# Reordered attention units, the shift FFN's first two groups ahead of its stage, and a shorter feature map

## The diff under test

Five things change. In the attention step, the value products go ahead of the third and fourth `max_scores`, which then stand directly in front of the picks; VectorE's statistics stand behind two reductions instead of three, and the splitting of the ternary weights is spread over three units. The setup and the first two groups of the shift FFN go into the last steps of the attention, each group waiting for its own four tiles. GpSimd's constants for the linear attention go into the last attention steps too. In the linear attention the bias of q and k has 1 added, so that phi = max(min(exp(y - 1), 1), y) with y one larger than before: the Relu of ScalarE is gone, and VectorE reads y in PSUM; the next projection into that bank waits for phi.

```diff
 # TensorE, attention step
                     if here:
                         scores(u, r)
-                    maximum(2)
                     if there(u - 2, UNITS):
                         values(u - 2, b, (r - 2) % RING)
+                    maximum(2)
                     maximum(3)
                     if here:
                         shift(u, b)
                         mask()
...
-                    if there(u - 2, UNITS):
-                        turn_sums(u - 2)
                     if b == 1 and there(w - 2):
                         out_project(w - 2, i)
+                    if there(u - 2, UNITS):
+                        turn_sums(u - 2)
+                    if isinstance(w, int):
+                        shift_ffn_ahead(w, b)
+            def shift_ffn_ahead(w, b):
+                if w == TILES and b == 0:
+                    pe.wait_ge(weights_in, 16 * len(loads))
+                    pe.wait_ge(exp_done, 2 * UNITS)
+                    turn_x2(0)
+                if w == TILES and b == 1:
+                    turn_x2(1)
+                if w == TILES + 1 and b == 0:
+                    pe.wait_ge(f_wk, 1)
+                    shift_ffn(0, 0)
+                if w == TILES + 1 and b == 1:
+                    shift_ffn(1, 1)
-            pe.wait_ge(x1_ready, TILES)
 # VectorE, attention step
-                        for g in range(G - 1):
-                            reduce_max(u + 1, 1 - b, g)
+                        reduce_max(u + 1, 1 - b, 0)
+                        reduce_max(u + 1, 1 - b, 1)
                     # fused_stats / residual_stats
+                    if c is not None and 2 * i + b:
+                        low_w4(c, 2 * i + b - 1)
                     if next_one:
-                        reduce_max(u + 1, 1 - b, G - 1)
-                    if b == 1 and c is not None:
-                        low_w4(c)
-                    if next_one:
+                        reduce_max(u + 1, 1 - b, 2)
+                        reduce_max(u + 1, 1 - b, 3)
                         read_max(u + 1, 1 - b)
...
+                    if b == 1 and there(w - 2):
+                        fuse(w - 2)
                     if there(u - 2, UNITS):
                         normalise(u - 2)
-                    if b == 1 and there(w - 2):
-                        fuse(w - 2)
+            def shift_ffn_ahead(w, b):
+                if w == TILES - 1 and b == 1:
+                    shift_weights()
+                if w == TILES and b == 1:
+                    mix(0, 0)
+                if w == TILES + 1 and b == 1:
+                    group2(0, 0)
+                if w == TILES + 2 and b == 0:
+                    group2(1, 1)
 # GpSimd
+            def shift_ffn_ahead(w, b):
+                if w == TILES - 1 and b == 0:
+                    linear_consts()
+                if w == TILES + 2:
+                    norm2(b, b)
 # linear attention: TensorE, ScalarE, VectorE
-                wait(pe, l_qread, t)
+                wait(pe, l_phi, t)
...
-                act.activation(relu3[k % 2][:], qk, ACT.Relu)
-                act.activation(ex3[k % 2][:], qk, ACT.Exp)
-                act.activation(va3[k % 2][:, :, 0:HD], ..., ACT.Copy).then_inc(l_qread, 1)
+                act.activation(va3[k % 2][:, :, 0:HD], ..., ACT.Copy)
+                act.activation(ex3[k % 2][:], qk, ACT.Exp, bias=minus[:, 0:1]).then_inc(l_qread, 1)
...
                 dve.scalar_tensor_tensor(out=phi[k % 4][:], in0=ex3[k % 2][:], scalar=1.0,
-                                         in1=relu3[k % 2][:], op0=ALU.min, op1=ALU.add).then_inc(l_phi, 1)
+                                         in1=QKV[:, 0:2 * P]..., op0=ALU.min, op1=ALU.max).then_inc(l_phi, 1)
```

More of the change, by code:

```diff
@@ L132, in windows @@
 def windows(eng, steps, chain=None, links=0):
-    for w, c in ((-2, None), (-1, None), (0, None), (1, None), (2, 0), (3, None)):
+    for w, c in ((-2, None), (-1, None), (0, None), (1, None), (2, 0), (3, 0)):
         steps(w, w % 2, c)
@@ L140, in windows @@
         steps(2 * n, 0, n - 1)
-        steps(2 * n + 1, 1, None)
+        steps(2 * n + 1, 1, n - 1)
     if chain:
         chain.after(TILES // 2 - 3, links)
-    for w, c in ((TILES - 2, PIECES - 2), (TILES - 1, PIECES - 1), (TILES, None), (TILES + 1, None), (TILES + 2, None)):
+    for w, c in ((TILES - 2, PIECES - 2), (TILES - 1, PIECES - 2), (TILES, PIECES - 1), (TILES + 1, PIECES - 1), (TILES + 2, None)):
         steps(w, w % 2, c)
@@ L278, in build @@
         fused = st("fused", [P, P])
+        st1 = st("st1", [P, 2, 6])
         mv = st("mv", [P, GT, 2])
@@ L313, in build @@
         xT3 = st("xT3", [P, P])
-        relu3 = [st(f"relu3{i}", [P, 2, P]) for i in range(2)]
         ex3 = [st(f"ex3{i}", [P, 2, P]) for i in range(2)]
@@ L466, in out_project @@
                 pe.matmul(Y, onT[2 * i + 1][:], wos[1][:], start=False, stop=True).then_inc(y_done, 1)
[L468 to L475, removed]
-                        if next_one:
[L477 to L482, removed]
-                    maximum(2)
-                    if there(u - 2, UNITS):
[L485 to L496, removed]
-                        turn_sums(u - 2)
-                    if b == 1 and there(w - 2):
-                        out_project(w - 2, i)
-            windows(pe, steps)
             K2, R2, V2, T2 = psum[0:4]
-            pe.wait_ge(weights_in, 16 * len(loads))
-            pe.wait_ge(x1_ready, TILES)
             def turn_x2(g):
@@ L531, in shift_ffn, with steps, maximum @@
                 mm.then_inc(f_v, 1)
[L533 to L536, removed]
+            def shift_ffn_ahead(w, b):
[10 more added lines that the diff above has]
+                    shift_ffn(1, 1)
+            def steps(w, i, c):
+                for b in range(2):
+                    u, r = 2 * w + b, 2 * i + b
+                    here, next_one = there(u, UNITS), there(u + 1, UNITS)
+                    def maximum(g):
+                        if next_one:
+                            max_scores(u + 1, (r + 1) % RING, g)
+                    maximum(0)
+                    maximum(1)
+                    if here:
+                        scores(u, r)
+                    if there(u - 2, UNITS):
+                        values(u - 2, b, (r - 2) % RING)
+                    maximum(2)
+                    maximum(3)
+                    if here:
+                        shift(u, b)
+                        mask()
+                    if there(u + 3, UNITS):
+                        project(u + 3, 1 - b)
+                    if next_one:
+                        turn_max(u + 1, 1 - b)
+                    if there(u - 3, UNITS):
+                        turn_back(u - 3, u + 2 if next_one else UNITS)
+                    if b == 1 and there(w - 2):
+                        out_project(w - 2, i)
+                    if there(u - 2, UNITS):
+                        turn_sums(u - 2)
+                    if isinstance(w, int):
+                        shift_ffn_ahead(w, b)
+            windows(pe, steps)
+            with pe.Fori(1, BATCH - 1) as n:
                 shift_ffn(2 * n, 0)
@@ L701, in groups @@
                 out_project3(TILES - 1)
-                pe.wait_ge(l_qread, TILES)
+                pe.wait_ge(l_phi, TILES)
                 pe.wait_ge(l_read, 3 * TILES)
@@ L767, in split_w4, with stage_x @@
                 act.activation(w4h[:, cols], w4[:, cols], ACT.Copy).then_inc(w4_high, 1)
+            def stage_x(g, turned, ready):
+                wait(act, turned, g)
+                if ready is f_xg:
+                    act.wait_ge(x1_ready, GT * (g + 1))
+                act.activation(xg[:].rearrange("p (t n) -> p t n", t=GT), X[:, bass.ds(GT * g, GT), :], ACT.Copy).then_inc(ready, 1)
+            def shift_ffn_ahead(w, b):
+                if w == TILES - 1 and b == 1:
+                    stage_x(0, f_tr, f_xg)
             def steps(w, i, c):
@@ L779, in steps @@
                         read_sums(u - 1)
-                    if b == 0 and c is not None:
+                    if i == 0 and b == 0 and c is not None:
                         act.wait_ge(w4_in, 16 * len(w4_loads))
                         split_w4(c)
+                    if isinstance(w, int):
+                        shift_ffn_ahead(w, b)
             for dst, src in w4_loads:
@@ L790, in _ @@
             own = Chain(act, act_own)
[L791 to L796, removed]
+            act.wait_ge(w4_ready, PIECES - 1)
             def read_xT2(g, h):
@@ L816, in group2 @@
                 act.activation(th[:], R2[:], ACT.Tanh, scale=0.5).then_inc(f_th, 1)
-            stage_x(0, f_tr, f_xg)
             read_xT2(0, 0)
@@ L853, in features @@
                 qk = QKV[:, 0:2 * P].rearrange("p (c n) -> p c n", c=2)
-                act.activation(relu3[k % 2][:], qk, ACT.Relu)
-                act.activation(ex3[k % 2][:], qk, ACT.Exp)
-                act.activation(va3[k % 2][:, :, 0:HD], QKV[:, 2 * P:3 * P].rearrange("p (h d) -> p h d", d=HD),
```

(125 more changed lines are left out.)

## The program it belongs to

```python
# block 1: window attention, twice ("local" and "global"), 16 heads of 8, windows of 128 tokens
qkv = (x @ proj) @ W_in.T + b_in
scores = q @ k.T / sqrt(8) + triu(ones, k=1)      # per head, added, not -inf
o = softmax(scores) @ v @ W_out.T + b_out
out1 = layernorm(w0 * local + w1 * global) * gamma + beta
# block 2: shift FFN (x_prev is x one token earlier)
r = sigmoid((mu_r * x + (1 - mu_r) * x_prev) @ W_r)
k = (mu_k * x + (1 - mu_k) * x_prev) @ W_k
out2 = r * (relu(k) ** 2 @ W_v)
# block 3: causal linear attention, 16 heads of 8
q, k = elu(x @ Wq.T + bq) + 1, elu(x @ Wk.T + bk) + 1;  v = x @ Wv.T + bv
num = q @ cumsum(k outer v);  den = q . cumsum(k)
out3 = (num / (den + 1e-6)) @ Wo.T + bo
# block 4: ternary FFN, 128 -> 512 -> 512 -> 512 -> 128
out4 = tlin(gelu(tlin(gelu(tlin(silu(tlin(x, w1)) * tlin(x, w2), h1)), h2)), w3)
```

## Baseline

| stage | about, us | PE busy there | what else |
|---|---|---|---|
| window attention | 25 to 757 | 97.8 of 100 us | DVE 76, ACT 82, POOL 58 |
| its last tiles, start of the shift FFN | 757 to 800 | 24.5 of 40 us (760 to 800) | POOL 29.9 of 40 |
| shift FFN | 793 to 867 | 36.4 of 40 us (800 to 840) | POOL 33.3, DVE 36.5 of 40 |
| linear attention | 867 to 1215 | 87.3 of 100 us | DVE 97.1, POOL 82.6, ACT 47.3 |
| ternary FFN | 1215 to 1576 | 200 of 200 us | DVE 123, ACT 149 |

### Its profile

How to read it: one execution, slowest core, us unless ns; L and a number is a source line. 1 busy time by engine, 2 the same in 40 slices (tenths; PEclk the granted TensorE clock), 3 DMA queues, 4 the chain that set the end, 5 groups by cost and what they waited for, 6 DMA issues and landing times.

```text
span 1576.2 us, 44856 instructions
## 1 busy us (share of the span) xinstructions
PE 1431.8 (91%) x14426; PEld 1035.5 (66%) x14426; DVE 1176.2 (75%) x2997; ACT 1053.8 (67%) x2347; POOL 919.4 (58%) x1421
## 2 busy tenths in 40 slices
PE   2999999999999999999596888888887999999996
PEld 1677777777777777777364555555554788888885
DVE  2577777777777777777587799999998566665664
ACT  1788888888888888888264444444443777777774
POOL 0165555565556565656678688888885244444443
PEclk7799999999999999999799799999999999999999
DMA  8000000000000000000000000000000000000000
GB/s 235 7 9 5 7 5 7 5 7 5 7 5 7 5 7 5 7 5 5 1 1 0 0 1 0 0 0 0 0 1 1 1 14 13 7 13 13 13 13 21
DMA packets 31928, 18.03 MB, mean 11 GB/s; under 512 B 2704, under 2 KB 30480, under 8 KB 31888
## 3 DMA queue, kind: packets, MB, share of 16 engines
q1 hardware_dynamic: 29008, 14.18, 3.2%
q10 hardware_dynamic: 2880, 3.35, 0.7%
HBM read 13.33 MB, written 4.19 MB: 11 GB/s over the span
## 4 chain that ended last, share of the span: by engine, by line
PE 65%; DVE 15%; issue 7%; POOL 5%; SPq 2%; POOLq 2%; ACT 1%; DVEq 1%; DMA 0%; ACTq 0%
PE bank L635 20%; PE bank L404 9%; PE bank L445 8%; PE bank L416 8%; PE bank L425 5%; DVE bank L1206 4%; DVE prod L1197 4%; PE bank L389 3%; PE bank L434 3%; PE bank L391 2%; PE bank L390 2%; DVE kvl L1187 2%; POOL rs L1321 2%; POOLq L1370 1%; DVE mxT L1046 1%
## 5 line engine op out<-in xcount | busy, mean ns | idle before, releaser
L1040 DVE TENSOR_REDUCE m<-bank 128x4 f32<-128x512 f32 x512 | 340.6, 688 | 55.8 <-PE bank L404 49.9
L761 ACT ACTIVATE probs<-bank 128x1024 f32<-128x1024 f32 x256 | 248.1, 1021 | 62.7 <-PE bank L434 62.7
L1350 POOL TENSOR_TENSOR kx<-kT,cst 128x512 fp32r<-128x512 f32 x128 | 133.3, 1042 | 179.4 <-ACT kT L740 179.4
L404 PE MATMUL bank<-kx,qr 32*128 32x512 f32 x512 | 204.3, 510 | 17.7 <-DVE mxT L1046 15.8
L743 ACT ACTIVATE qx<-bank,bqs,cst 128x128 f32<-128x128 f32 x512 | 194.2, 478 | 0.0
L1451 POOL TENSOR_TENSOR hal<-gated,hah 128x512 fp32r<-128x512 f32 x64 | 82.1, 1293 | 170.1 <-ACT hah L926 169.9
L404 PEld LDWEIGHTS bank<-kx,qr 32*128 32x128 f32 x512 | 79.5, 184 | 145.2 <-DVE m L1040 106.8
L1415 POOL TENSOR_TENSOR kv<-va,phi 128x1152 f32<-128x1152 f32 x64 | 149.1, 2330 | 35.0 <-DVE phi L1181 35.0
L864 ACT ACTIVATE kvh<-kv 128x720 fp32r<-128x720 f32 x64 | 51.4, 803 | 172.2 <-POOL kv L1415 172.2
L416 PE MATMUL bank<-qx,kT 32*128 32x512 f32 x1024 | 159.8, 624 | 0.3 <-ACT probs L761 0.3
L935 ACT ACTIVATE hid<-bank,scol 128x512 f32<-128x512 f32 x128 | 88.4, 691 | 85.9 <-PE bank L635 85.7
(11 more groups left out here) (196 smaller groups left out, 3894.6 us busy)
## 6 DMA issues: line engine op xcount, KB each, us to landing
xTw<-in_xT SPq DMA_DIRECT2D x64, 64.0 KB, 1.8
X<-in_x SPq DMA_DIRECT2D x8, 512.0 KB, 10.6
out_y<-X SPq DMA_DIRECT2D x16, 256.0 KB, 2.3
w<-in_h1T ACTq DMA_DIRECT2D x1, 1024.0 KB, 10.0
w<-in_h2T ACTq DMA_DIRECT2D x1, 1024.0 KB, 13.1
cst<-in_cst SPq DMA_DIRECT2D x1, 392.0 KB, 3.3
w<-in_w3T ACTq DMA_DIRECT2D x1, 256.0 KB, 5.3
w<-in_w1T ACTq DMA_DIRECT2D x1, 256.0 KB, 6.0
```

Source lines behind the costliest of these rows:

```text
L404: pe.matmul(M[:, g % 2 * 512:(g % 2 + 1) * 512], qr[r][rows, :], kx[r][rows].rearrange("p j k -> p (j k)"), start=True, stop=True).then_in ...
L761: act.activation(probs[b][:, 2 * half:2 * half + 2].rearrange("p g j q -> p (g j q)"), S[:, half * 1024:(half + 1) * 1024], ACT.Exp).then_ ...
L1040: dve.tensor_reduce(m32[b][:, g, 0:J], M[:, g % 2 * 512:(g % 2 + 1) * 512].rearrange("p (j k) -> p j k", k=P), AX.X, ALU.max, negate=True) ...
L1350: pool.tensor_tensor(kx[r][:], kT[r][:].unsqueeze(1).to_broadcast([P, J, P]), cst[:, C_MK:C_MK + J].unsqueeze(2).to_broadcast([P, J, P]), ...
```

## Forecast, written ahead of the run

TensorE was taken to pace the attention, GpSimd the handover and, after the change, the linear attention's tile. Terms of 26, 7 and 25 us sum to 58 us less: 1516 us, range 1486 to 1547.

## On the chip

Change in run time: -1.2%.

The changed kernel takes 1556.09 us (median of four runs, 1550.88 to 1559.39) beside 1574.12 us before: a ratio of 0.9879, with a 95% interval of 0.9848 to 0.9910. That is faster by some 18 us, not by 58; the time lies above the predicted range.

What follows compares the result with a forecast made beforehand.

Steps and rivals of the forecast that it cites:

- a better order of TensorE's queue in the attention: Attention: value products earlier remove one changeover, 0.3 us a unit, less 0.1 us; net 0.2 us times 128, about 26 us.
- idle time of GpSimd in the handover: Behind the attention: moved constants fill GpSimd's 3.33 us idle before the first norm and gaps while last tiles drain; 7 us.
- a shorter ring in the linear attention: Linear attention: ring of outer products, rounding, ScalarE's reads and phi, about 5.2 us a tile, loses 0.4; about 25 us.
- the attention's term: Attention: 0.3 us a unit gained by TensorE's order, 0.1 us lost to later reductions; net 0.2 us, about 26 us.
- The later start itself: Attention: the last two reductions start about 1 us later, so the transpose of the maxima waits some 0.1 us a unit.
- a stalled transpose as the way to a slower kernel: Attention: later reductions stall the transpose 0.5 us every unit and phi gets no shorter: about 1593 us; slower had chance 0.04.
- The reason given for it: Attention: the reduction is done when the third maxima product comes, and one changeover (5.0 us in 100 us) goes.
- The reading of phi: Linear attention: phi, 1.06 us, looks held up by GpSimd's kvl in SBUF; one operand in PSUM should give 0.35 us.

## Afterwards

### Why the prediction was right in direction and wrong in size

The prediction was 1516 us, 58 us less, from three parts: 26 us from a better order of TensorE's queue in the attention, 7 us from idle time of GpSimd in the handover, 25 us from a shorter ring in the linear attention. Measured were 1556.09 us beside 1574.12.

**The main cause: a new wait took back all that the attention's new order gave.** The change also spreads the splitting of the ternary weights over three units, and puts the first part of it, the subtraction that needs ScalarE's rounded weights, between VectorE's second and third reduction of the maxima; before, it stood behind the fourth and did not wait. ScalarE rounds that piece at the end of its own step, late in the very unit in which VectorE now asks for it. VectorE stood for 1.39 us in every fourth unit, 43.4 us in all; the two reductions behind came late, TensorE's transpose of the maxima waited 1.01 us, and that unit took 6.48 us beside neighbours of 5.31 us. With the rounding moved one piece ahead, and nothing else, the kernel took 1522.88 us: the wait cost 33 us. The step that failed is the attention's term, net 0.2 us a unit or 26 us. It charged VectorE with the later start of the last two reductions alone (0.1 us a unit) and put the subtraction now in front of them at nothing, without a reason. The later start itself cost less than expected: with the new order alone the transpose waited for no reduction. The prediction did name a stalled transpose as the way to a slower kernel, but from the reductions' later start; the stall came from the wait for ScalarE.

**The order of TensorE's queue: right, and hidden.** The prediction gave 0.2 us a unit, 26 us. With the new order alone, on top of the kernel before, it took 1550.40 us beside 1577.21, 27 us less, and the mean unit went from 5.61 to 5.42 us. The reason given for it was half wrong. The third maxima product was to stop waiting for its reduction, and did: that wait fell from 14.9 to 1.0 us in 100 us. But no changeover ahead of the value products went; their weight loads waited longer, 12.9 us instead of 5.0. This costs nothing, since TensorE's matmul queue is busy with the scores in that time. What is gained is that the third product no longer stands alone between scores and value products, 0.22 to 0.50 us of the chain, and that two maxima products ahead of the picks take the 0.26 us that one took. That the size came out nearly as forecast is in part luck. That a weight load overlaps running matmuls only in other row groups is stated by the Trainium skill (TensorE: Matmul & The Clock Gate, "The mechanism" in the part on packing small matmuls). The trace after agrees in one place and not in another: the loads of the value products, which use all rows, wait 0.76 us and start at 411.28, when the scores are all but through (411.35); but a load of the projection that also uses all rows starts at 407.19, inside a product on all rows. So it is not shown that this rule holds up the value products' loads.

**The handover: mis-sized.** 7 us were credited for filling GpSimd's idle time. From the value products of unit 122, near the end of the attention, to the start of the linear attention the changed kernel takes 123.8 us; the kernel with the old attention and handover takes 126.5 us. With the wait for the rounding gone it is 123.7 us, beside 125.5 us with the order alone. So the new handover gave 2 to 3 us. GpSimd's 11 us of constants moved in front of the last tiles' norms (753.79 to 764.78), which are themselves the chain at that point, and 3.74 us of idle time came up later, ahead of the last norm.

**The linear attention: right.** 25 us were expected, from a tile of about 4.8 us; the tile went to 4.81 us and the stage from 346.6 to 324.7 us, 21.9 us. Alone on the kernel before, this part took 1556.79 us, as much as the whole change: it is the measured gain. The reading of phi held: with both inputs in SBUF it took 1.06 us and ended 0.28 us after a GpSimd instruction on SBUF that ran beside it, but 0.43 us where GpSimd stood idle; with one input in PSUM it takes 0.41 us and ends 0.28 us before that instruction does. GpSimd's wait for phi (0.45 us in a tile) went, and its own work then limits the tile, as expected. The Trainium skill (GPSIMD Engine Reference, "1. Specifications") says that GpSimd's SBUF interfaces are shared with VectorE, with contention where a VectorE instruction has two SBUF inputs; the two forms of phi agree with it.

The parts add up: 27 us for the order and 20 us for the linear attention (1577.21 less 1556.79) make 47 us, and with the wait gone the whole change gave 54 us (1577.21 less 1522.88) of the 58 that were forecast. Of the 7 us between, the traces show 4 us in the attention (656.0 us from the first value products to those of unit 122, beside 660.2 with the order alone) and 2 us in the handover. The 4 us come with the weights' splitting in three parts and the later sums; which of the two gives them was not tested.

### What to carry to other kernels

When small side work is spread into the gaps of an engine's queue, ask for each piece when its input is made, in the other engine's own step, and not only whether the gap is long enough: a piece that waits holds up everything behind it. Giving the producer a lead of one round cost nothing here and was worth 33 us. And a change with several parts is summed over all of them, the ones called tidying too; a total near that of one part may hide a gain and a loss of the same size.

### What the runs showed that was not expected

- A longer wait in the weight-load queue can go with a faster kernel: 5.0 to 13.6 us in 100 us ahead of the value products with the new order alone, with the unit 0.19 us shorter.
- The contention moved: VectorE's kvl, with two SBUF inputs, went from 0.52 to 0.74 us in the mean, now that it starts while GpSimd's kvl still runs (1011.02 us, to 1011.38), and GpSimd's kv from 2.31 to 2.47 us. The 0.16 us of kv are part of phi's gain given back, an estimate of 10 us over 64 tiles; what lengthens kv was not tested.
- TensorE's order and the order of the sums are bound together: with the rounding ahead and the old order of TensorE under the new one of VectorE, the kernel took 1563.60 us, 41 us above the same kernel with both new.
